# Router logits with the router as the stationary operand, three-operand routing steps, and a new order of work

## The diff under test

The router's 8 columns become the stationary operand and the 256 tokens stream, so the logits come out across (8 x 256); ScalarE copies them to SBUF, and TensorE turns them back to 128 tokens x 8, two turns, ahead of the same softmax. Four steps of the routing on VectorE become `scalar_tensor_tensor` with a factor of 1. The written order of the steps is new on every engine, with a new table of banks.

```diff
-        logits = bank[:, BANK_OF["logits"], 0:PAIR * EX].rearrange("p (b e) -> p b e", b=PAIR)
+        logits_across = bank[0:EX, BANK_OF["logits"], 0:TOK2]
+        logits = bank[:, BANK_OF["logits"], TOK2:TOK2 + PAIR * EX].rearrange("p (b e) -> p b e", b=PAIR)
+        logits_laid = h[2][0:EX, 0, :]
...
+                def lay_logits():
+                    if active(i, ROUTE):
+                        act.wait_ge(across_ready, gr + 1)
+                        nc.scalar.activation(logits_laid, logits_across, ACT.Copy).then_inc(across_laid, 1)
...
                 def route_share():
-                        nc.vector.tensor_tensor(r_p[:], r_exp[:], wide(r_rsum[:], EX), ALU.mult).then_inc(r_step, 1)
+                        nc.vector.scalar_tensor_tensor(out=r_p[:], in0=r_exp[:], scalar=1.0, in1=wide(r_rsum[:], EX), op0=ALU.mult,
+                                                       op1=ALU.mult).then_inc(r_step, 1)
...
                 def route_equal(j):
-                        nc.vector.tensor_tensor(r_eq[:], (r_p, r_rest)[j][:], wide(r_top[:, :, j], EX), ALU.is_equal)\
-                            .then_inc(r_step, 1)
+                        nc.vector.scalar_tensor_tensor(out=r_eq[:], in0=(r_p, r_rest)[j][:], scalar=1.0, in1=wide(r_top[:, :, j], EX),
+                                                       op0=ALU.mult, op1=ALU.is_equal).then_inc(r_step, 1)
...
                 def route_hot(j):
-                        nc.vector.tensor_tensor(r_hot[j][:], falling[:], wide(r_first[:], EX), ALU.is_equal).then_inc(r_step, 1)
+                        nc.vector.scalar_tensor_tensor(out=r_hot[j][:], in0=falling[:], scalar=1.0, in1=wide(r_first[:], EX),
+                                                       op0=ALU.mult, op1=ALU.is_equal).then_inc(r_step, 1)
...
                 def normalize3():
+                        wait(dve, logits_ready, gr)
                         normalize(2, gr, x2)
...
                 def route():
                     wait(pe, *freed_before(i, "logits"))
+                    for k, (wp, xp) in enumerate(PRODUCTS):
+                        for c in range(C):
+                            last = nc.tensor.matmul(logits_across, router_t[:, wp, c, :], turned_h3[:, xp, c, :],
+                                                    start=(k == 0 and c == 0), stop=(k == 2 and c == C - 1))
+                    last.then_inc(across_ready, 1)
+
+                def turn_logits():
+                    if not active(i, ROUTE):
+                        return
+                    wait_alone(pe, across_laid, gr + 1)
                     for b in range(PAIR):
-                        for k, (wp, xp) in enumerate(PRODUCTS):
-                            for c in range(C):
-                                last = nc.tensor.matmul(logits[:, b, :], turned_h3[:, xp, c, b * TOK:(b + 1) * TOK],
-                                                        router_t[:, wp, c, :], start=(k == 0 and c == 0),
-                                                        stop=(k == 2 and c == C - 1))
+                        last = nc.tensor.transpose(logits[:, b, :], logits_laid[:, b * TOK:(b + 1) * TOK], ident[0:EX, 0:EX])
                     last.then_inc(logits_ready, 1)
```

TensorE's new order around the router (`-` before, `+` after), as one sample of the new orders:

```diff
                 turn_h3()
                 self_scores(6)
                 turn_h1()
-                self_scores(7)
                 self_weights(3)
                 self_weights(4)
+                self_scores(7)
+                route()
+                cross_scores(0)
+                cross_scores(1)
                 self_weights(5)
-                cross_scores(0)
-                route()
-                cross_scores(1)
+                turn_logits()
+                cross_scores(2)
                 project_k1(0)
-                cross_scores(2)
+                project_k1(1)
                 self_weights(6)
                 self_weights(7)
```

More of the change, by code:

```diff
@@ L40 @@
 BANK_USERS = [
[L41 to L50, removed]
+    ("turn_ctx", CROSS, 3), ("s0", SELF, 0), ("s1", SELF, 4), ("s2", SELF, 1), ("f4", EXPERTS, 6),
+    ("turn_h2", CROSS, 5), ("k2", CROSS, 2), ("s3", SELF, 0), ("q2", CROSS, 5), ("o2", ROUTE, 4),
+    ("s4", SELF, 3), ("f5", EXPERTS, 6), ("s5", SELF, 1), ("f6", EXPERTS, 4), ("v2", CROSS, 0),
+    ("f7", EXPERTS, 3), ("turn_h3", ROUTE, 5), ("s6", SELF, 6), ("turn_h1", PROJECT, 4), ("s7", SELF, 3),
+    ("logits", ROUTE, 0), ("c0", CROSS, 5), ("c1", CROSS, 4), ("c2", CROSS, 2), ("k1", PROJECT, 1),
+    ("q1", PROJECT, 5), ("c3", CROSS, 6), ("t0", CROSS, 0), ("v1", PROJECT, 3), ("t1", CROSS, 4),
+    ("c4", CROSS, 0), ("attended", CROSS, 1), ("f0", ROUTE, 4), ("t2", CROSS, 2), ("t3", CROSS, 6),
+    ("turn_o1", SELF, 5), ("c5", CROSS, 3), ("t4", CROSS, 0), ("c6", CROSS, 2), ("f1", ROUTE, 6),
+    ("c7", CROSS, 5), ("o1", SELF, 0), ("t5", CROSS, 3), ("t6", CROSS, 3), ("f2", ROUTE, 2), ("t7", CROSS, 6),
+    ("f3", ROUTE, 0), ("turn_r", CROSS, 4),
 ]
@@ L276, in decoder_layer @@
         logits_ready, r_maxed, r_exped = sem("logits_ready"), sem("r_maxed"), sem("r_exped")
+        across_ready, across_laid = sem("across_ready"), sem("across_laid")
         r_step, r_tail, routed, bias_routed = sem("r_step"), sem("r_tail"), sem("routed"), sem("bias_routed")
@@ L280, in decoder_layer @@
             sem("expert_ready"), sem("base_ready"), sem("first_summed"), sem("second_scaled"), sem("second_summed"))
-        passed = {e: sem(f"passed_{n}") for n, e in (("sp", nc.sync.engine), ("pool", nc.gpsimd.engine), ("dve", nc.vector.engine))}
+        passed = {e: sem(f"passed_{n}") for n, e in (("sp", nc.sync.engine), ("pool", nc.gpsimd.engine), ("dve", nc.vector.engine), ("pe", nc.tensor.engine))}
         block = stack.enter_context(nc.Block())
@@ L430, in iteration @@
                 lay_q2()
-                load_context()
+                store()
                 spread_w()
                 lay_k1()
-                store()
+                load_context()
                 lay_q1()
@@ L587, in iteration @@
                 deviation3()
-                clear_operands()
                 sum_second()
@@ L591, in iteration @@
                 residual2()
+                clear_operands()
                 lay_k1()
@@ L595, in iteration @@
                 route_sum()
+                base()
                 clear_v2()
-                base()
                 residual1()
@@ L784, in iteration @@
                 high_o2()
+                self_exps(0)
                 high_h2()
-                self_exps(0)
+                self_exps(1)
                 high_k2()
-                self_exps(1)
                 self_exps(2)
@@ L792, in iteration @@
                 self_exps(4)
+                self_exps(5)
                 scale_second(2)
-                self_exps(5)
                 scale_second(3)
@@ L798, in iteration @@
                 self_exps(6)
+                lay_logits()
                 self_exps(7)
+                split_later()
+                cross_exps(0)
                 router_exps()
-                cross_exps(0)
+                high_k1()
                 cross_exps(1)
-                split_later()
-                high_k1()
-                high_q1()
                 copy_turned(0)
                 cross_exps(2)
+                high_q1()
                 cross_exps(3)
+                cross_exps(4)
+                split_experts()
                 copy_turned(2)
                 high_o1()
-                cross_exps(4)
+                copy_turned(4)
                 cross_exps(5)
-                copy_turned(4)
                 cross_exps(6)
@@ L816, in iteration @@
                 scale_second(0)
+                spread_r()
                 copy_turned(6)
-                spread_r()
                 copy_r()
                 scale_second(1)
-                split_experts()
             pipeline(act, iteration)
@@ L1200, in iteration @@
                 low_ctx()
-                low_o2()
-                low_h2()
-                sum_first(2)
+                scale_biases()
                 self_max(1)
                 statistics1()
+                aggregate1()
                 self_invert(0)
+                low_h2()
+                low_o2()
+                self_max(2)
+                self_invert(1)
+                sum_first(2)
+                self_max(3)
                 low_k2()
-                self_max(2)
-                aggregate1()
+                normalize1()
+                self_invert(2)
+                split_first()
                 add_x2()
-                self_invert(1)
-                self_max(3)
                 statistics_x2()
-                normalize1()
                 aggregate_x2()
-                self_invert(2)
                 self_max(4)
@@ L1220, in iteration @@
                 normalize3()
-                sum_first(3)
                 self_invert(3)
                 self_invert(4)
+                sum_first(3)
                 add_v2()
-                scale_biases()
                 self_max(6)
```

(88 more changed lines are left out.)

## The program it belongs to

```python
x = x + attn(layernorm(x))             # 16 heads, softmax over the query axis
x = x + xattn(layernorm(x), ctx)       # 16 heads, window of 64 tokens to either side
x = x + ffn(layernorm(x))

def ffn(x):                            # x: (4096, 256)
    logits = x @ router_w.T            # router_w: (8, 256)
    probs = softmax(logits)
    topk_vals, topk_idx = top_k(probs, 2)
    topk_w = topk_vals / (topk_vals.sum(-1, keepdims=True) + 1e-06)
    expert_out = einsum('nh,eho->eno', x, expert_weights)     # (8, 256, 256)
    combined = take_along_axis(expert_out, topk_idx)          # the two chosen experts' rows
    return ((combined + topk_vals) * topk_w).sum(over the two)
```

## The kernel as it stood

| | |
|---|---|
| Median of 3 runs | 753.9 us (750.25 to 755.56) |
| Profiled execution | 754.81 us, span 753.0 us |
| TensorE matmul busy | 677.4 us (90%) |
| TensorE weight load busy | 571.7 us (76%) |
| VectorE busy | 634.8 us (84%) |
| ScalarE busy | 588.8 us (78%) |
| GpSimd busy | 291.0 us (39%) |
| Chain that ended last | PE 61%, DVE 15%, issue 8%, SPq 5% |

### Its profile

How to read it: one execution, slowest core, us unless ns; L and a number is a source line. 1 busy time by engine, 2 the same in 40 slices (tenths; PEclk the granted TensorE clock), 3 DMA queues, 4 the chain that set the end, 5 groups by cost and what they waited for, 6 DMA issues and landing times.

```text
span 753.0 us, 21180 instructions
## 1 busy us (share of the span) xinstructions
PE 677.4 (90%) x5954; PEld 571.7 (76%) x5954; DVE 634.8 (84%) x2391; ACT 588.8 (78%) x2578; POOL 291.0 (39%) x440
## 2 busy tenths in 40 slices
PE   0465789999999999999999999999999999989877
PEld 0445668888888788888878787887878787878665
DVE  6657789898989989989898999999898999877653
ACT  2374989797988888797979889797979888884732
POOL 7213131444444433334444443333434444323334
PEclk9875999999999999999999999999999999989798
DMA  6613434233343343232333333332323333303000
GB/s 176 190 42 84 114 110 119 77 95 99 99 115 98 98 111 98 73 96 72 90 103 98 112 98 98 99 96 71 91 77 98 111 98 98 99 17 84 16 1 28
DMA packets 79339, 68.69 MB, mean 91 GB/s; under 512 B 12985, under 2 KB 79297, under 8 KB 79297
## 3 DMA queue, kind: packets, MB, share of 16 engines
q1 hardware_dynamic: 79296, 68.20, 32.8%
HBM read 13.38 MB, written 4.19 MB: 23 GB/s over the span
## 4 chain that ended last, share of the span: by engine, by line
PE 61%; DVE 15%; issue 8%; SPq 5%; DMA 3%; ACT 3%; POOL 3%; DVEq 0%; POOLq 0%; ACTq 0%
PE bank L1442 18%; PE bank L1302 9%; PE bank L1314 7%; PE bank L1387 5%; PE bank L1292 4%; SPq L365 4%; PE bank L1343 4%; PE bank L1375 4%; PE small L1361 4%; PE bank L1403 3%; DVE bank L931 3%; PE bank L1421 3%; ACT space L637 2%; DVE h L868 2%; DVE nmax L931 2%
## 5 line engine op out<-in xcount | busy, mean ns | idle before, releaser
L637 ACT ACTIVATE space<-bank,nmax 128x128 f32<-128x128 f32 x1024 | 367.4, 431 | 42.8 <-DVE nmax L931 18.2
L637 ACT ACTIVATION_READ_ACCUMULATOR space<-bank,nmax 128x1 f32 x1024 | 264.5, 270 | 0.0
L1442 PE MATMUL bank<-w_experts,turned_h 128*128 128x512 f32 x768 | 213.9, 409 | 1.2 <-ACT space L701 0.7
L1442 PEld LDWEIGHTS bank<-w_experts,turned_h 128*128 128x128 f32 x768 | 135.4, 191 | 23.8 <-ACT space L701 0.9
L931 DVE CUSTOM_DVE_ANT_0 bank<-bank,mask 128x128 f32<-128x128 f32 x512 | 132.7, 322 | 8.1 <-PE bank L1375 6.2
L516 POOL TENSOR_TENSOR space<-space 128x256 f32<-128x256 f32 x128 | 95.8, 748 | 17.5 <-ACT space L715 1.6
L874 DVE TENSOR_REDUCE nmax<-bank 128x4 f32<-128x512 f32 x128 | 86.9, 679 | 5.0 <-PE bank L1343 3.9
L1387 PE MATMUL bank<-ident,space 128*128 128x128 f32 x512 | 79.4, 284 | 2.9 <-ACT space L637 2.7
L468 POOL TENSOR_SCALAR rstd<-moments 128x2 f32<-128x2 f32 x48 | 10.8, 225 | 183.0 <-DVE moments L861 183.0
L955 DVE SCALAR_TENSOR_TENSOR space<-bank,r_c,space 128x256 f32<-128x256 f32 x128 | 61.6, 481 | 19.7 <-POOL space L570 11.4
L715 ACT ACTIVATE space<-bank,r_c 128x256 f32<-128x256 f32 x128 | 56.2, 508 | 22.5 <-PE bank L1442 11.3
(11 more groups left out here) (115 smaller groups left out, 1312.4 us busy)
## 6 DMA issues: line engine op xcount, KB each, us to landing
qs<-q_split SPq DMA_DIRECT2D x192, 128.0 KB, 2.4
ks_in<-k_split SPq DMA_DIRECT2D x96, 128.0 KB, 2.5
ks<-k_split SPq DMA_DIRECT2D x96, 128.0 KB, 2.4
x_in<-in_x SPq DMA_DIRECT2D x16, 256.0 KB, 2.7
c_in<-in_ctx SPq DMA_DIRECT2D x16, 256.0 KB, 2.9
out<-space SPq DMA_DIRECT2D x16, 256.0 KB, 2.3
space<-in_L_ffn_expert_weights SPq DMA_DIRECT2D x3, 512.0 KB, 6.5
w_tok<-w_row SPq DMA_DIRECT2D x64, 4.0 KB
```

The costliest lines, as they stand in the source:

```text
L637: last = nc.scalar.activation(e[:, u % SLOTS, hh, b, :], scores[:, col:col + P], ACT.Exp, bias=nmax[:, u, hh * PAIR + b:hh * PAIR + b + 1] ...
L1442: last = nc.tensor.matmul(bank[:, bank_of(f"f{f}"), :], turned_h3[:, xp, c, b * TOK:(b + 1) * TOK], WE[:, wp, c, col:col + 2 * D], start=( ...
```

## Measured

New time over old: 1.0114, so slower.

The changed kernel took 763.1 us (median of 4 runs, 761.8 to 763.4) against 754.7 us for the kernel before (4 runs): a ratio of 1.0114, with a 95% interval of 1.0083 to 1.0145. It is slower by 8.3 us by the medians, 1.1%. Its profiled execution took 761.8 us, with a span of 760.0 us.

What follows compares the result with a forecast made beforehand. The prediction took TensorE to bound the steady part, the chain running over it except for a stretch on VectorE. From 753.9 us it took 5 for the router and 6 for the wait, giving about 743 us, range 728 to 757.

Steps and rivals of the forecast that it cites:

- the splits of the weights: First two passes: the new order also moves the weight splits; counted as nothing either way.
- 6 us from a wait of VectorE: Steady part: TensorE's 0.79 us wait for VectorE's copy can go; about half of 11 us over 14 passes counted.
- 5 us from the router: Router on TensorE: matmuls and turns take 0.93 us in place of 1.23, 0.30 us less in each of 16 passes.
- if the new form doesn't wait for GpSimd: One-hot step on VectorE: condition under which TensorE's 0.79 us wait for VectorE's copy can go, counted as 6 us.
- The price of that wait: TensorE's wait for VectorE's copy: 0.79 us over 14 passes, 11 us; 6 counted, as the next wait stands close behind.
- The rival named for the other side: Turn waits about 1 us behind ScalarE's exponentials in 16 passes, reordered queues restore the 0.79 us wait: about 760 us; slower by over 1%: 0.14.

## Review

### Why the prediction was wrong

Forecast was 743 us, faster; measured was 763.1 us against 754.7 us, slower by 1.1%.

**The main cause of the loss was counted as nothing.** The prediction looked at the first passes only for the splits of the weights and counted nothing for them. The diff also moves the scaling of the biases to the front of VectorE's order. There it waits for the biases' transfers until 9.38 us, where VectorE had begun its statistics at 3.77 us, and TensorE's first turn comes at 23.00 us in place of 16.98 us. With this one step put back the changed kernel took 757.1 us in place of 763.1 (its ratio to the kernel before fell from 1.0114 to 1.0052); with this one step moved, the old kernel took 759.8 us in place of 753.2 (ratio 1.0074). So 5 to 6 us of the 8.3 us come from one step (4.7 us by the ratios, 6.0 us by the medians), out of the way of the router altogether. In the old kernel TensorE began 6.02 us late and nothing later made that up. The rest of the distance from the forecast is that the two gains, 6 us from a wait of VectorE and 5 us from the router, did not come.

**The three-operand form does not keep VectorE from waiting for GpSimd.** The prediction took the one-hot step's 797 ns against 170 ns of a three-operand step as a matter of form, and made its 6 us hang on "if the new form doesn't wait for GpSimd". The two groups differed in when they ran; no run shows a difference by form. With the new form alone the kernel took 753.8 us against 753.2 us, and the step still lasted 1.68 us and ended with GpSimd's cast. In the changed kernel the one-hot step is short because it runs before the cast, and the sum of the shares has taken its place under it: 965 ns on average in place of 149, and TensorE still waits 0.75 us a pass for VectorE's copy (7.5 us in 10 waits, before 7.6 us in 9). For such a hold the Trainium skill has a rule in "SBUF — State Buffer", section "SBUF: two separate sides": VectorE and GpSimd share a pair of ports as an exclusive lock, which whoever starts first keeps for the whole instruction, and a VectorE instruction with two SBUF inputs needs it against a GpSimd instruction that reads SBUF. The trace agrees: the cast, which reads SBUF, starts at 388.03 us, the sum of shares at 388.84, and both end at 389.93 to 389.94, while a step that reads PSUM and SBUF ran under the same cast in its usual 0.69 us.

**The price of that wait was about right.** The prediction priced it at 11 us and counted 6, since another wait might stand close behind. In the old order none did: with the old one-hot step, in its old form, moved behind the cast (and two of VectorE's maxima and a split of weights brought forward in its place), the kernel went from 754.4 to 742.5 us. In the changed order, one place for the sum of shares took it from 757.1 to 751.6 us, 5.5 us, near the half that was counted. What failed is not the price but the means: the lever was the step's place in VectorE's order, not its form.

**TensorE's work on the router shrank as forecast, but its 5 us did not come.** The matmuls and turns hold TensorE for 0.92 us, against 0.93 us forecast and 1.25 us before. The pass as a whole kept little of it. Eight passes of the loop, each row from one context turn to another (start:end, length, busy us of TensorE with its number of matmuls, then the other engines): the kernel before, the changed kernel, the changed kernel with the biases put back and the sum of shares one place later, and the kernel before with its one-hot step behind the cast:

```profile
265.65:599.50 333.85, 326.87 (x2981) 277.55 (x2977) 306.31 (x1184) 287.44 (x1281) 137.92 (x208) 1.00 0.34 95
273.54:605.23 331.69, 325.71 (x2944) 272.15 (x2945) 310.81 (x1185) 289.58 (x1289) 137.93 (x208) 1.00 0.34 95
269.00:595.41 326.41, 325.57 (x2944) 272.65 (x2945) 304.26 (x1184) 289.77 (x1289) 137.05 (x208) 1.00 0.35 97
264.29:589.56 325.27, 324.99 (x2980) 278.67 (x2977) 294.51 (x1185) 287.80 (x1281) 137.81 (x208) 1.00 0.35 97
```

In the changed kernel TensorE is busy 40.71 us a pass in place of 40.86: 0.15 us less, half of the 0.30 us forecast. In the last two rows it is busy over 99% of the time, so nothing but its own work sets the pass; yet the pass with the new router and the new order is 40.80 us, and with the old router it is 40.66. These two differ in their orders too, so what the router's form alone is worth there is not shown; as ordered here it saves nothing. With the new router alone in the old order the kernel took 759.3 us against 754.4 us. There TensorE idles for 0.97 us in each pass for VectorE's copy, where it had idled for 0.84 us, and our reading is that time saved on TensorE ahead of that wait only lengthens the idling. What counts ahead of it is when the logits arrive at VectorE, and the way over ScalarE's copy and a second trip to TensorE is longer: 2.16 us from the router's first matmul to the maximum, against 1.74 us. In that run VectorE idled 0.32 us for the logits in each pass, and the pass grew by 0.24 us. The turn's place in that run was chosen for it, so the size of the loss belongs to that order; in the changed kernel the order lays other work between.

**The rival named for the other side, 760 us, came near the measured time by luck.** Half of its way came true: the wait for the copy was put back by the reordered queues. TensorE's turn did not stall for 1 us behind the exponentials, and the start, which made most of the loss, was not in it.

**What stays open.** With the biases put back the changed kernel is still 0.5% slower than the kernel before (757.1 us; ratio 1.0052, interval 1.0033 to 1.0072). Read from the profiled executions of these two alone: from TensorE's first turn of a context to the fifth it loses 5.5 us (59.94 to 228.38 us against 60.84 to 223.74), and over the last three of these four passes TensorE's waits add up to 6.6 us in place of 2.7. From there to the last turn of a context it wins 5.3 us back: 0.3 us in each of ten passes, and 2.2 us in the eleventh, which ran at a granted clock of 1.00 where the kernel before had 0.92. After that turn it loses 2.6 us (681.85 to 755.0 against 682.47 to 753.0), at a granted clock of 0.87 against 0.88. So the order was not free in the fill and the drain, for which the prediction counted nothing. The two kernels without the wait for the copy say the same: 751.6 us with the new order, 742.5 with nearly the old one, and in their profiled executions, of 749.5 and 740.0 us, 4.6 us of the 9.5 lie ahead of the fifth turn and 3.7 behind the last. One part of the drain is seen: the new table gives two of the last experts' units, `f4` and `f5`, the same bank, and TensorE waits for VectorE to empty it:

```profile
745.69 4.47 PE L1460 MATMUL bank<-w_experts,turned_h 128*128 128x512 f32 x18 [1.64 <-DVE space L964]
```

That row is of the changed kernel with the biases put back; the kernel before runs all 48 matmuls there without a wait. No run put the bank or the first passes' order back alone, so how the 4 us divide, and why, is not shown.

### What to carry to other kernels

When a diff moves steps in an engine's written order, read for each engine what now stands first and what transfer it waits for; a 0.4 us step that waits for a late transfer cost 5 to 6 us here. A small step whose mean is several times that of its like should be looked at pass by pass beside what the other engines run at the time: the cure was to move it, not to rewrite it. And before counting time saved on the busiest engine, look whether it idles at the end of that stretch: here it did, 0.84 us a pass, and a longer way of the logits through the other engines came with a longer pass.

### What the runs showed of the hardware that was not expected

- A VectorE instruction on 128x2 or 128x16 elements can last as long as the rest of GpSimd's instruction beside it: 1.10 us in place of 0.15 us, up to 1.89 us for the one-hot step. The trace books this as the step's own duration and not as a wait.
- The first normalization may be held in the same way, which was not tested: two instructions that take 0.73 us in the steady part last 10.65 us, from 6.19 to 16.84 us, while GpSimd fills four buffers with zeros, as its timeline of the kernel before shows:

```profile
6.10 1.80 POOL L529 MEMSET ks_in<- 128x2048 f32 x1
7.84 5.25 POOL L529 MEMSET qs<- 128x4096 f32 x2
13.04 3.65 POOL L529 MEMSET ks<- 128x4096 f32 x1
```

  The normalization ends 0.15 us after the third of these rows does (16.69 us). In the changed kernel both come 6.02 us later with the same distance. In the changed kernel with the biases put back the normalization took 11.73 us and ended at 17.68 us, 0.46 us after the next fill (17.22 us). No run here took the fills away.
